# The first layer norm of a graph network kernel, moved from a pass over the nodes to the gathered rows of the first loop

## What was changed

The setup stage no longer touches x: the loads, norms and stores of `h0_tab` are gone, its edge buffers lie elsewhere so that ScalarE clears the accumulators at its start, and nothing else is interleaved with the edge work. The first loop gathers rows of x itself. VectorE takes the statistics of the next chunk's 16 gathered tiles and of the node tile of the self term (17 in all), ScalarE norms and clips them in place, in two parts; TensorE's quads wait for that. Two of the four one-hots of a chunk move from ScalarE to VectorE. The second (node) norm is cut: its statistics stay at the end of a turn, its offsets, relu, transposes and products come in the next turn, later than before. The attention loops keep their order.

```diff
 (setup: half_stats(0..13) of VectorE, the 14 norms of ScalarE, x_load and the h0_tab stores of the DMA queue are removed)
-                            sp.dma_start(self_h[:, k, :], h0_tab[bass.ds(n * P, P), :]).then_inc(s["self_in"][k], 16)
 ScalarE:
+                        def row_norm(n, k, part):
+                            if part == 0:
+                                act.wait_ge(s["row_agg"], NORM * n + NORM)
+                                nc.scalar.activation(rstd[:, :], mvg[:, :, 1], ACT.Sqrt,
+                                                     bias=eps_c[:, 0:1]).then_inc(s["row_std"], 1)
+                            act.wait_ge(s["row_nb"], n + 1)
+                            for t in range(part * CT // 2, (part + 1) * CT // 2):
+                                nc.scalar.activation(slots[:, k, t, 0:D], slots[:, k, t, 0:D], ACT.Relu,
+                                                     bias=nbias[:, t:t + 1], scale=rstd[:, t:t + 1]
+                                                     ).then_inc(s["row_relu"], 1)
+                        def self_norm(n, k, first):
+                            if not first:
+                                act.wait_ge(s["self_tr"], n - (SLOTS - 1))
+                            nc.scalar.activation(self_h[:, k, :], self_x[:, k, :], ACT.Relu,
+                                                 bias=nbias[:, CT:NORM], scale=rstd[:, CT:NORM]
+                                                 ).then_inc(s["row_relu"], 1)
                         def chunk(g, c, ga=None, nth=None, left=2):
...
+                            if not gat and nth != 0:
+                                norm_std(act, g.n + (c - 1))
                             if ahead:
                                 one_hot(g2, c2, 0, nth2)
                             if not gat:
                                 if nth != 0:
+                                    norm_relu(act, g.n + (c - 1), nth == 1)
+                                self_copy(g.n + c, nth == 0)
+                                if left >= 1:
+                                    row_norm(g.n + (c + 1), slot(c + 1), 0)
+                                if nth != 0:
                                     h_copy(act, g.n + (c - 1))
-                                self_copy(g.n + c, nth == 0)
+                                if left >= 1:
+                                    row_norm(g.n + (c + 1), slot(c + 1), 1)
+                                    self_norm(g.n + (c + 1), slot(c + 1), nth is not None and nth + 1 < SLOTS)
                             if ahead:
                                 one_hot(g2, c2, 1, nth2)
                             if not gat and nth != 0:
                                 z_copies(act, g.n + (c - 1), nth == 1)
...
-                            if ahead:
-                                if gat:
-                                    hot_copy(g2, c2, 0, nth2)
+                            if ahead and gat:
+                                hot_copy(g2, c2, 0, nth2)
                                 one_hot(g2, c2, 2, nth2)
                             if not gat:
                                 mean_copy(act, g.n + c, nth == 0)
...
-                            if not gat:
-                                norm_std(act, g.n + c)
-                                norm_relu(act, g.n + c, nth == 0)
 TensorE:
                         def quad(g, c, q, nth, between=None, left=2):
...
-                                pe.wait_ge(s["rows"][k], rows_in(g, c, left))
+                                if q < 2:
+                                    pe.wait_ge(s["onehot"], 2 * n + q + 1)
+                                else:
+                                    pe.wait_ge(s["hot_dve"], QT * (2 * n + q - 1))
+                                pe.sem_inc(pe_turn, 1)
+                                pe.wait_ge(s["row_relu"], NORM * n + QT * q + QT)
...
                             quad(g, c, 0, nth, left=left)
                             if not gat:
-                                if nth != 0:
-                                    h_transposes(pe, g.n + (c - 1))
                                 self_transposes(g, c, n, nth == 0)
...
                             quad(g, c, 1, nth, left=left)
                             if not gat and nth != 0:
-                                z_products(pe, g.n + (c - 1))
+                                h_transposes(pe, g.n + (c - 1))
...
                             quad(g, c, 2, nth, (lambda: carry_rows(n + 1)) if more else None, left)
                             if not gat:
+                                if nth != 0:
+                                    z_products(pe, g.n + (c - 1))
                                 mean_transposes(pe, n, nth == 0)
                                 self_products(n, nth == 0)
 VectorE:
+                        def row_stats(g, c, part, left=2):
+                            k = slot(c)
+                            n = g.n + c
+                            if part == 0:
+                                dve.wait_ge(s["rows"][k], rows_in(g, c, left))
+                                for t in range(CT // 2):
+                                    V.bn_stats(stats[:, t, :], slots[:, k, t, 0:D]).then_inc(s["row_stats"], 1)
+                                return
+                            for t in range(CT // 2, CT):
+                                V.bn_stats(stats[:, t, :], slots[:, k, t, 0:D]).then_inc(s["row_stats"], 1)
+                            dve.wait_ge(s["self_in"][k], 16 * (g.use + c // SLOTS) + 16)
+                            V.bn_stats(stats[:, CT, :], self_x[:, k, :]).then_inc(s["row_stats"], 1)
+                        def row_scales(n, first=False):
+                            dve.wait_ge(s["row_stats"], NORM * n + NORM)
+                            if not first:
+                                dve.wait_ge(s["row_relu"], NORM * n)
+                            dve.sem_inc(dve_turn, 1)
+                            for t in range(NORM):
+                                V.bn_aggr(mvg[:, t, :], stats[:, t, :]).then_inc(s["row_agg"], 1)
+                        def row_offsets(n):
+                            dve.wait_ge(s["row_std"], n + 1)
+                            V.reciprocal(rstd[:, :], rstd[:, :]).then_inc(s["row_rs"], 1)
+                            dve.wait_ge(s["row_rs"], n + 1)
+                            V.scalar_tensor_tensor(out=nbias[:, :], in0=mvg[:, :, 0], scalar=-1.0, in1=rstd[:, :],
+                                                   op0=ALU.mult, op1=ALU.mult).then_inc(s["row_nb"], 1)
+                        def hot_tiles(g, c, q, nth=None):
...
+                            for t in range(QT):
+                                col = CT + q * QT + t
+                                V.tensor_scalar(onehot[:, b, t, :], lanes[:, :], rec_f[:, c, col:col + 1], 0.0,
+                                                ALU.add, ALU.is_equal).then_inc(s["hot_dve"], 1)
 (chunk; x1_offsets is the part of x1_norm behind its aggregates)
+                            if normed:
+                                row_stats(g1, c1, 0, left - 1)
                             add(g, c, 0, base[0], first)
+                            if not gat and not start:
+                                x1_offsets(dve, g.n + (c - 1))
+                            if normed:
+                                row_stats(g1, c1, 1)
+                                row_scales(n + 1)
...
                             add(g, c, 1, base[1], first)
+                            if normed:
+                                row_offsets(n + 1)
...
                             if not gat:
-                                if not start:
-                                    z_tails(dve, g.n + (c - 1), tiles[0:PAIRS])
                                 self_bias(g, c, n)
+                                if left >= 2:
+                                    hot_tiles(g2, c2, 2, nth2)
                             add(g, c, 2, base[2], first)
                             if not gat:
                                 self_sum(slot(c), n)
+                                if left >= 2:
+                                    hot_tiles(g2, c2, 3, nth2)
...
                             add(g, c, 3, base[3], first)
...
                             if not gat:
+                                if not start:
+                                    z_tails(dve, g.n + (c - 1), tiles[0:PAIRS])
                                 x1_norm(dve, n)
...
-        aggregate("sage", h0_tab, False)
+        aggregate("sage", x, False)
```

## What the kernel has to compute

```python
h = jnp.maximum(_layernorm(x, axis=-1), 0.0)
msgs = h[src]
neigh_sum = jax.ops.segment_sum(msgs, dst, num_segments=N_NODES)
h_neigh = (neigh_sum / jnp.maximum(deg, 1.0)[:, None]) @ W_neigh.T
x = x + h @ W_self.T + b_self + h_neigh
h = jnp.maximum(_layernorm(x, axis=-1), 0.0)      # then two attention layers on h
```

## Baseline

| what | value |
|---|---|
| measured, median of 3 | 6300.75 us (6293.42 to 6307.73) |
| the profiled execution | 6300.09 us, span 6298.3 us |
| first gather of the first loop, last one | 156.6 us, 2122.2 us |
| 600 to 1000 us: PE, DVE, ACT, POOL busy | 299.0, 177.8, 221.6, 303.1 us; granted clock 0.85 |
| one-hot, ScalarE (lines 1198, 1201) | 4 x Abs in 1.28 us, then 0.72 us |
| add to the accumulators, VectorE (line 1522) | 0.88 us for the two of one quad |
| copies of PSUM, ScalarE (lines 809, 828; 836) | 0.58 us each; 0.36 us each of two |
| sum and node statistics, VectorE (lines 901 to 908) | 1019.13 to 1021.01 us |

### One profiled run, no edit

One profiled execution on the slowest core, in us unless ns is written; L12 is line 12 of the kernel. 1 busy time (PEld: TensorE's weight loads), 2 busy tenths in 40 slices (PEclk: granted clock), 3 DMA queues, 4 the chain that ended last, 5 costly groups with the idle time before them and its releaser, 6 DMA issues. The chain is left out here.

```text
span 6298.3 us, 118926 instructions
## 1 busy us (share of the span) xinstructions
PE 4924.7 (78%) x24993; PEld 3830.7 (61%) x24993; DVE 4259.9 (68%) x12482; ACT 3874.5 (62%) x10738; POOL 4529.8 (72%) x4712
## 2 busy tenths in 40 slices
PE   1677777777777688888888888867888888888886
PEld 0566666665666466666666666655656666666664
DVE  6344444444444378888888877857888888888887
ACT  4555555555555367777777777756666666666664
POOL 0777777777777477777777777747777777777774
PEclk9888888888888799999999999988999999999998
DMA  7566666666665455555555555535555555555554
GB/s 222 167 177 179 177 178 176 177 177 179 177 177 176 122 141 148 150 150 150 149 148 149 150 150 148 147 103 143 147 145 148 144 148 149 144 149 148 144 147 114
DMA packets 656586, 977.95 MB, mean 155 GB/s; under 512 B 174316, under 2 KB 505707, under 8 KB 655757
## 3 DMA queue, kind: packets, MB, share of 16 engines
q0 software_dynamic: 225072, 627.70, 37.9%
q1 hardware_dynamic: 431270, 347.99, 17.6%
HBM read 786.14 MB, written 189.07 MB: 155 GB/s over the span
## 5 line engine op out<-in xcount | busy, mean ns | idle before, releaser
L1165 POOL DMA_INDIRECT slots<-z_tab,rec x3126 | 3035.7, 971 | 997.6 <-issue 940.5
L1338 PE MATMUL pair<-slots,onehot 128*128 128x260 f32 (+1 forms) x9408 | 2674.1, 427 | 605.0 <-DMA slots<-h_tab,rec 557.2
L1338 PEld LDWEIGHTS pair<-slots,onehot 128*128 128x128 f32 x9408 | 1851.3, 208 | 1002.1 <-issue 733.3
L1198 ACT ACTIVATE onehot<-lanes,rec 128x128 f32<-128x128 f32 x4704 | 1496.2, 390 | 1347.7 <-PE pair L1338 1336.2
L1165 POOL DMA_INDIRECT slots<-h_tab,rec x1563 | 1490.7, 954 | 629.8 <-issue 471.0
L1522 DVE SCALAR_TENSOR_TENSOR acc<-pair,rec,acc 128x260 f32 (+1 forms) x2352 | 1030.3, 478 | 667.8 <-PE pair L1338 630.2
L1629 DVE TENSOR_TENSOR slots<-slots,ps_w 128x1040 f32<-128x1040 f32 x784 | 941.5, 1222 | 94.9 <-PE ps_w L1415 83.0
L1386 PE MATMUL ps_x<-w_self_neigh,er_x 128*64 128x128 f32 x6272 | 842.8, 284 | 81.2 <-ACT w_self_neigh L1210 81.2
L1201 ACT ACTIVATE onehot<-onehot,one_c 128x512 f32<-128x512 f32 x1176 | 848.6, 722 | 38.2
L1386 PEld LDWEIGHTS ps_x<-w_self_neigh,er_x 128*64 128x64 f32 x6272 | 697.8, 141 | 201.1 <-ACT w_self_neigh L1210 156.7
L1371 PE MATMUL ps_d<-ident,onehot 128*128 128x128 f32 x1568 | 261.7, 293 | 161.2 <-ACT onehot L1201 160.9
(11 more groups left out here) (223 smaller groups left out, 5440.5 us busy)
## 6 DMA issues: line engine op xcount, KB each, us to landing
z_tab<-node_z SPq DMA_DIRECT2D x396, 132.0 KB
node_in<-hin_tab SPq DMA_DIRECT2D x398, 128.0 KB
slots<-z_tab,rec POOLq DMA_INDIRECT x3126
node_lhs<-x_tab SPq DMA_DIRECT2D x200, 128.0 KB
out<-wz SPq DMA_DIRECT2D x199, 128.0 KB
node_in<-x_tab SPq DMA_DIRECT2D x198, 128.0 KB
x_tab<-node_in SPq DMA_DIRECT2D x198, 128.0 KB
hin_tab<-er_x SPq DMA_DIRECT2D x198, 128.0 KB
```

The lines of the kernel that those rows point to most:

```text
L1165: pool.indirect_dma_start(slots[:, k, t, 0:width], None, table, bass.IndirectOffsetOnAxis(ap=rec[:, c, t:t + 1], axis=0),).then_inc(s["row ...
L1198: nc.scalar.activation(onehot[:, b, t, :], lanes[:, :], ACT.Abs, bias=rec_f[:, c, col:col + 1]).then_inc(s["wz0"], 1)
L1338: last = T.matmul(banks[(QUADS * c + q) % BANKS][:, 0:cols_in], onehot[:, b, t, :], slots[:, k, q * QT + t, 0:cols_in], start=(t == 0), st ...
```

## Expected

The prediction took a closed ring of waits, 30.3 us a turn, to replace GpSimd's 20.07 us as the first loop's limit: 98 turns give +1000 us, minus 80 for the setup, so 6300 + 920 = 7220 us, range 7070 to 7400.

## Measured

The kernel now needs 17.0% more time.

The changed kernel takes 7373.62 us, the median of 4 runs (7371.01 to 7374.29), against 6301.42 us for the kernel before (4 runs as well): 1.1702 times as long (95% interval 1.1688 to 1.1716). The profiled execution has a span of 7369.1 us, 1070.8 more than before.

What follows compares the result with a forecast made beforehand.

Steps and rivals of the forecast that it cites:

- What bounded the loop before: First loop before the change: GpSimd sets the pace, 16 gathers at 1.25 us, 20.07 us a chunk, 98 chunks.
- The setup: Stage before the first loop: without the first norm, gathers start at 75 us instead of 156.6, so 80 us fall away.
- VectorE's front of the turn: First loop, VectorE: register loads, means, 17 statistics and aggregates, adds, node offsets; about 13.3 us until row offsets are out.
- The way through ScalarE: First loop, ScalarE: 17 relus (8.6 us), copy between halves (0.58), one-hot (2.0), z copies (0.7), then mean copy (0.6).
- The middle of the ring: First loop, from the row offsets through ScalarE's relus and copies to the mean products: 12.5 us.
- The mean products: First loop, TensorE: 1.9 us plus a hop, with 0.3 us added for a lower clock; VectorE's sum and node statistics follow.
- The sum: Whole kernel: 98 turns of 30.3 us against 20.07, +1000 us, minus 80 of setup; 6300 + 920 = 7220 us.
- The strongest other side: First loop: register loads and waits overlap the statistics, GpSimd stays the limit at 20.07 us, 6220 us; faster given 0.06.

## Looking back

### Why the prediction came out as it did

The main cause: a closed ring of waits of 31.6 us per turn (one chunk of the first loop) took the place of GpSimd's 20.07 us (16 gathers at 1.25 us) as what sets the first loop. A ring is a chain of instructions over several engines, each waiting for the one before, that comes back to its start one turn later. With the same instructions in another order of ScalarE's list (its three small copies ahead of the relus of the rows) the turn fell to 24.5 us and the kernel from 7373.6 to 6678.5 us. Work and slots were the same, so the order of the waits made that difference. The 4.4 us a turn that were left above 20.07 are read as a shorter ring from the waits alone; no run shows it.

- **What bounded the loop before.** The forecast said GpSimd, with 16 gathers at 1.25 us, and all other engines with room. That held: before, GpSimd waited 3.0 us in 1200 for TensorE to free slots. After the change a gather keeps GpSimd busy for 0.97 us (0.95 before), but GpSimd waits 448.8 us in 1200 for slots. No engine is over 60% busy (230 us of 400 at the most). The Trainium skill, Perfetto Trace Analysis, Identifying the Most-Contended Engine, calls the engine with the highest occupancy the most contended, judges TensorE by its weight loads and its arithmetic and not by its matmul time, and says to optimize that engine first. Here VectorE stood at 54% and TensorE's weight loads at 45%, and the 700 us came from the order of work of ScalarE, which was 50% busy.
- **The setup.** The forecast took 80 us off. The first gather starts 74.4 us earlier. Right, 6 us off.
- **VectorE's front of the turn.** Forecast 13.3 us from the end of one turn's node statistics to the row offsets; the timeline has 1001.18 to 1014.04 us, 12.9, so it was sized right within 0.4 us. That it counts was tested: with eight statistics of 2.7 us moved into one of VectorE's waits in five turns of six, the kernel took 7196.2 us, 177 less.
- **The way through ScalarE: this step missed.** The forecast led the ring through all 17 relus, a one-hot, the z copies and the mean copy. With the second eight relus left out the kernel took 7378.1 us, no less; with the first eight left out it took 6952.4 us, 421 less. So the ring leaves ScalarE after the first half: relus, h copy (ScalarE's copy of the transposed node rows), TensorE's z products, mean transposes, self products and last quad, then on VectorE a one-hot, the add and the tails (small copies of the z products, which serve the attention, and an add of the bias), and only these let the mean products start. The mean products write PSUM that the tails read, and the kernel makes them wait for all five instructions of the tails. The last read of that PSUM ended at 1027.30 us; the bias add behind it, to 1027.90 us, touches only SBUF, so 0.6 us of the wait is the semaphore's count and not the buffer. The forecast left out that the change moves the tails behind the last add: before, they were done 2.7 us ahead of the mean products. Its own path ended 2 us ahead of the real one (mean copy done at 1025.97 us, products started at 1027.96). That two paths lay so close is luck, and by it the sum came near.
- **The middle of the ring, mis-sized.** From the offsets to the mean products the forecast had 12.5 us, the timeline 13.9 (1014.04 to 1027.90); the path that it named took 11.9 (1014.08 to 1025.97). The z products alone took 1018.65 to 1022.30 us, 3.65, where they took 1.9 before, at 687 ns a matmul against 402.
- **The mean products, mis-sized too.** Forecast 1.9 us and a hop, with 0.3 us added for a lower clock; they took 3.05 us in this turn, at a granted clock of 0.64, and 2.5 us on average (94.0 us in 38 turns). VectorE's sum and statistics behind them took the 2.0 us foreseen.
- **The sum.** Forecast 30.3 us a turn and 7220 us; measured 31.85 us in the turn shown, 31.6 on average, and 7373.6 us. 98 x (31.6 - 30.3) = 127 us of the 154 us between them is the turn, 6 us the setup; the rest was not taken apart.
- **The strongest other side** was that loads and waits overlap the statistics and GpSimd stays the limit, 6220 us. It did not come: VectorE runs the parts of its front one behind the other, and its idle time ahead of the means, where the kernel loads registers, is 1.5 us a turn (56.3 us in 38 turns) as it was before.

Not tried: a kernel with the tails' PSUM apart from that of the mean products, which would cut the link itself. That the link closes the ring is read from the waits and from the two runs with half of the relus left out.

### What to carry to other kernels

When work moves into a software pipeline, follow one turn around through every engine's list, in order, until it comes back to its start: the longest such ring sets the turn even when each engine is half idle. A wait on a buffer (here PSUM that VectorE's tails still read) can close a ring as well as a wait on data, and it does not show in the dataflow; look also at what else the semaphore counts. To tell which of two near branches closes it, take the same work away from each in turn: here one gave 421 us and the other nothing.

### What the runs showed of the hardware that was not expected

TensorE's clock sat inside the ring. Windows of the changed kernel over the z products and over the quad behind them, and of the kernel before over its z products:

```profile
1018.60:1022.40 3.80, 3.75 (x11) 2.95 (x12) 0.00 (x0) 3.80 (x8) 1.02 (x2) 0.56 0.23 75
...
1023.00:1026.00 3.00, 2.33 (x11) 1.71 (x9) 1.05 (x5) 2.94 (x9) 0.00 (x0) 1.00 0.00 0
```

```profile
1010.30:1012.50 2.20, 2.20 (x11) 1.89 (x11) 0.88 (x2) 1.77 (x6) 1.59 (x3) 1.00 0.40 106
```

After 4.3 us of idle time the z products ran at a granted clock of 0.56, that is mostly at 1.2 GHz, and the quad behind them at 1.00, 2.4 GHz; before they followed a quad at once and had 1.00. With the first eight relus left out, one turn shows them after 0.72 us of idle time at 1.00 again, in 2.05 us. The wait in the ring so cost about 1.7 us more in the products behind it (3.65 against 1.94 us before). The Trainium skill, TensorE: Matmul & The Clock Gate, What's actually happening, says that the throttled state is the default and that activity releases it; the trace agrees, with 0.56 behind the wait and 1.00 after it.
